# Rows of the edge tables moved from tile order to partition order inside a group, with the index arithmetic that this needs

## The chip, the cores and the metric

The kernel runs on one core of a Trainium2 chip. The metric is the device time of one launch in microseconds (us); lower is better. A profile is one execution recorded instruction by instruction.

## The reference

`x` has 100,000 rows of 128 floats. There are 25,000 edges, each with a source node, a destination node (sorted by destination), an attribute row of 128 and a weight. Four graph blocks follow each other, each as a residual with a layer norm:

```python
x = _layernorm(x + _L0_gnn_ref(x, edge_index, edge_weight, gamma, beta))   # 2 GCN layers, norm, elu
x = _layernorm(x + _L1_gnn_ref(x, edge_attr, edge_index_t, W_obj, ...))    # relu message per edge, summed by destination
x = _layernorm(x + _L2_gnn_ref(x, edge_index, W1_self, W1_neigh, ...))     # 2 SAGE layers, mean over neighbours
x = _layernorm(x + _L3_gnn_ref(x, edge_index))                             # LightGCN, degree-scaled sum
```

Every layer gathers rows by source (`x[row]`), scales them, sums them by destination (`segment_sum`) and updates the destination rows. A node without an incoming edge gets the same result as if its sums were zero.

## The kernel before, in words

Edges are padded to 25,088 = 28 groups (`NG`) of `GW` = 896 edges. A group is `G` = 7 tiles of `P` = 128 edges: the edge with number `t*P + p` sits in SBUF at partition `p`, tile `t`. A buffer of a group is 128 partitions by 896 floats, 448 KB. All products are f32.

Nodes are handled in two ways. *Dense* work computes every node as if it had no incoming edge (`Chain`, lines 281 to 467), in 448 KB pieces that are read and written with 3,584 contiguous bytes for each partition (`node_rows`). *Edge* work corrects the nodes that have incoming edges. For it the program keeps tables in DRAM with one row of 512 bytes for each edge: `src_x` (x of the source), `dst_x` (x of the destination), and `level1` to `level5`. A level table has 2 x 25,088 rows: in the first half the updated destination rows of this level, one for each edge, and in the second half (offset `EP`) what the source node is at this level if it has no incoming edge. `idx_lvl` says for each edge which of the two rows is its source: the row of the first edge of the source's own run of edges, if the source has incoming edges, or the edge's own row in the second half.

The stages, one after the other with a barrier between them:

1. Counting and indices, 0 to 210 us. GpSimd gathers `x` by source into a ring; ScalarE's and SyncE's queues store the ring to `src_x` (L847, `store_ring`).
2. Dense and source chain, 210 to 900 us. The source chain reads `src_x` as flat rows and writes the second halves of the level tables as flat rows; both with 3,584 bytes for a partition. VectorE makes the match matrices.
3. A short block that turns degrees and first edges into weights and `idx_lvl` (L1105 to L1123, `wt_dve`), VectorE with two ScalarE steps. Nothing else runs in it.
4. Six levels. Each has a *gather stage* (`gather_beside_dense` for levels 0, 1, 3, 4 and 5, `relational_beside_dense` for level 2), in which the rows are gathered by source (L1290 and L1445, GpSimd, seven indirect DMAs for a group), weighed, multiplied with the match matrix and stored as `sums`, while dense work shares the engines; and then an *update stage* (`update_rows`), which reads the sums (L1677), the carries between tiles (L1682, L1683) and the destination rows (L1686, and in levels 1 and 4 a second table at L1691), computes, and stores the next level table (L1728). Level 5 stores to `out` by indirect DMA from GpSimd (L1771).

In the shared stages the dense products and the sums take turns in four PSUM places (`Places`). Within a stage each engine has a fixed order of work, written down as due times in a plan (`Plan`, `staggered`), and waits on semaphores for what it needs. SyncE issues all the plain DMAs of a stage in its own fixed order. Four buffers (`US`) are in turn.

What the change touches is how a group's rows lie in `src_x`, `dst_x` and the level tables as seen from edges:

```python
def edge_rows(ap, g):
    return ap[bass.ds(g * GW, GW), :].rearrange("(k p) d -> p k d", p=P)
```

Row `g*GW + k*P + p` of the table is tile `k`, partition `p`; a partition's seven rows are 64 KB apart, so each plain DMA of this kind moves pieces of 512 bytes. It is used at L847 (28 stores), L1238 (28 stores of `dst_x`), L1247 (28 loads), L1410 (28 loads), L1686 (168 loads), L1691 (56 loads) and L1728 (140 stores): 476 DMAs of 448 KB. `sums`, `match`, `x`, `out` and the flat rows of the source chain lie with 3,584 bytes for a partition and are not touched. The indirect gathers move rows of 512 bytes.

Of the kernel before, what the change touches and what calls it, by code (L numbers as in the profile page):

```python
# [24 lines left out]
ALU = mybir.AluOpType  # L25
ACT = mybir.ActivationFunctionType
F32 = mybir.dt.float32
F16 = mybir.dt.float16
BF16 = mybir.dt.bfloat16
I32 = mybir.dt.int32  # L30
AX_X = mybir.AxisListType.X

P = 128
EPS = 1e-5
US = 4
G = 7
GW = G * P
# [148 lines left out]
def phase_semaphores(nc, ctx, suffix):  # L186

    used = []

    def sem(name):  # L190
        used.append(nc.alloc_semaphore(name + suffix))
        return used[-1]

    def clear():
        nc.clear_and_free_semaphores(used)
        nc.all_engine_barrier()  # L196

    ctx.callback(clear)
    return sem
# [287 lines left out]
def gnn_kernel(nc, x, src, dst, edge_attr, edge_weight, ln_gamma, ln_beta, W_obj, b_obj, W_rel,  # L487
# [3 lines left out]
    ET = -(-E // P)  # L491
    EP = ET * P
    HB = ET // 2
    NG = ET // G
# [6 lines left out]
    with ExitStack() as root:  # L501
        root.enter_context(nc.allow_non_contiguous_dma(reason="small columns and edge id blocks"))

        def sb(name, shape, dt=F32):
            return root.enter_context(nc.sbuf_tensor(name, shape, dt))
# [41 lines left out]
        idx_out = sb("idx_out", [P, ET], I32)  # L547
        edge_no = sb("edge_no", [P, ET])
        edge_no_i = sb("edge_no_i", [P, ET], I32)
        in_deg = sb("in_deg", [P, ET])  # L550
        starts = sb("starts", [P, ET])
# [29 lines left out]

        def edge_rows(ap, g):

            return ap[bass.ds(g * GW, GW), :].rearrange("(k p) d -> p k d", p=P)


        with ExitStack() as ctx:
# [3 lines left out]
            filled, pool_done = sem("filled"), sem("pool_done")  # L591
# [54 lines left out]
            @block.gpsimd  # L646
            def _(pool):
                pool.iota(ids_i[:, :, :, :], [[0, 2 * 2 * P]], base=PAD, channel_multiplier=0).then_inc(filled, 1)
                pool.memset(w_tb[:, :, :], 0.0).then_inc(filled, 1)
                pool.memset(same[:, :, :], 0.0).then_inc(filled, 1)  # L650
                pool.memset(ones3[:, :], 1.0).then_inc(filled, 1)
                pool.memset(bias3[:, :, :], 0.0).then_inc(filled, 1)
                for j in range(US):
                    pool.memset(carry_in[j][:, :, :], 0.0).then_inc(filled, 1)
                pool.memset(ones_sq[:, :], 1.0).then_inc(pool_done, 1)
                pool.memset(ident[:, :], 0.0).then_inc(pool_done, 1)
                pool.wait_ge(pool_done, 2)

                pool.affine_select(out=ident[:, :], in_=ident[:, :], compare_op=ALU.not_equal, fill=1.0, base=0,
                                   pattern=[[-1, P]], channel_multiplier=1).then_inc(pool_done, 1)  # L660

                pool.affine_select(out=upper[:, :], in_=ones_sq[:, :], compare_op=ALU.is_gt, fill=0.0, base=0,
                                   pattern=[[1, P]], channel_multiplier=-1).then_inc(pool_done, 1)
                pool.iota(iota_i[:, :], [[1, HI]], base=0, channel_multiplier=0).then_inc(pool_done, 1)
                pool.iota(edge_no_i[:, :], [[P, ET]], base=0, channel_multiplier=1).then_inc(pool_done, 1)
                pool.memset(eps_t[:, 0:1], EPS).then_inc(pool_done, 1)
                pool.memset(eps_t[:, 1:2], EPS * EPS).then_inc(pool_done, 1)

                pool.wait_ge(dve_done, 12)
                for b in range(2):  # L670
                    pool.affine_select(out=reach[:, 0, b, :], in_=reach[:, 0, b, :], compare_op=ALU.is_gt, fill=0.0,
                                       base=-b * HB, pattern=[[1, ET]], channel_multiplier=-1).then_inc(pool_done, 1)
                    pool.affine_select(out=reach[:, 1, b, :], in_=reach[:, 1, b, :], compare_op=ALU.is_gt, fill=0.0,
                                       base=b * HB, pattern=[[-1, ET]], channel_multiplier=1).then_inc(pool_done, 1)
# [111 lines left out]
        with ExitStack() as ctx:  # L786
# [57 lines left out]
            def store_ring(engine, n):  # L844

                engine.wait_ge(rows_in[n % RING], 16 * G * (n // RING + 1))
                engine.dma_start(edge_rows(src_x, n), wide(ring(n))).then_inc(rows_out[n % RING], 16)  # L847
# [248 lines left out]
        with ExitStack() as ctx:  # L1096
            sem = phase_semaphores(nc, ctx, "")

            v, a = sem("wt_dve"), sem("wt_act")
            block = ctx.enter_context(nc.Block())  # L1100
            out_src, in_src, first_src = info[:, 0, :, 2], info[:, 0, :, 1], info[:, 0, :, 0]

            @block.vector
            def _(dve):
                dve.tensor_tensor(tmp[:, 0, :], out_src, in_deg[:, :], ALU.mult).then_inc(v, 1)  # L1105
                dve.reciprocal(w_mean[:, :], in_deg[:, :]).then_inc(v, 1)
                dve.tensor_scalar(starts[:, :], starts[:, :], -float(4 * HI * LO), float(4 * HI * LO), ALU.mult,
                                  ALU.add).then_inc(v, 1)

                dve.tensor_scalar(tmp[:, 2, :], in_src, 0.5, None, ALU.is_gt).then_inc(v, 1)  # L1110
                dve.tensor_scalar(edge_no[:, :], edge_no[:, :], float(EP), None, ALU.add).then_inc(v, 1)
                dve.wait_ge(v, 5)
                dve.tensor_tensor(starts[:, :], starts[:, :], dstP[:, :], ALU.add).then_inc(v, 1)
                dve.tensor_tensor(first_src, first_src, edge_no[:, :], ALU.subtract).then_inc(v, 1)
                dve.wait_ge(v, 7)
                dve.tensor_copy(idx_out[:, :], starts[:, :]).then_inc(v, 1)
                dve.tensor_tensor(first_src, first_src, tmp[:, 2, :], ALU.mult).then_inc(v, 1)
                dve.wait_ge(v, 9)
                dve.tensor_tensor(first_src, first_src, edge_no[:, :], ALU.add).then_inc(v, 1)
                dve.wait_ge(v, 10)  # L1120
                dve.tensor_copy(idx_lvl[:, :], first_src).then_inc(v, 1)
                dve.wait_ge(a, 2)
                dve.tensor_tensor(w_gcn[:, :], tmp[:, 0, :], wP[:, :], ALU.mult).then_inc(v, 1)  # L1123

            @block.scalar
            def _(act):
                act.wait_ge(v, 1)
                act.activation(tmp[:, 0, :], tmp[:, 0, :], ACT.Ln).then_inc(a, 1)
                act.wait_ge(a, 1)
                act.activation(tmp[:, 0, :], tmp[:, 0, :], ACT.Exp, scale=-0.5).then_inc(a, 1)  # L1130
# [816 lines left out]
def build(nc, shapes):  # L1947
    args = [nc.dram_tensor(f"in_{n}_dram", s, d, kind="ExternalInput").ap() for n, s, d in shapes]
    out = nc.dram_tensor("out_0_dram", shapes[0][1], F32, kind="ExternalOutput").ap()
    gnn_kernel(nc, *args, out)  # L1950
# [16 lines left out]
```

## Time and profile before

| | us |
|---|---|
| median of 3 runs | 4099.7 (4094.15 to 4102.9) |
| the profiled execution, its own time | 4091.69 |
| its span, first to last instruction | 4090.0 |
| PE busy | 3233.0 (79%) |
| DVE busy | 2791.3 (68%) |
| ACT busy | 2406.6 (59%) |
| POOL busy | 2375.0 (58%) |
| mean of HBM traffic over the span | 191 GB/s, 780.76 MB |

PE is TensorE, DVE VectorE, ACT ScalarE, POOL GpSimd, SP SyncE. The shares are averages over stages with different limits, so a stage has to be read by itself.

### The profile page before, as it was taken

The numbers are of one execution on the slowest core, as the hardware profiler recorded it, in microseconds if no ns is written. First come the engines' busy times: TensorE is split into PE (matmuls) and PEld (weight loads), VectorE is DVE, ScalarE is ACT, GpSimd is POOL, SyncE is SP. The second block draws the span as 40 slices with busy tenths as digits, with TensorE's granted clock in tenths as the row PEclk, the third lists the DMA queues.
The fourth block names the chain that finished last, engine by engine and source line by source line (L and its number), as shares of the span: only waits on it lengthen the run. The fifth ranks groups of instructions, "written<-read, shape, count | busy, mean of one in ns | idle before, by whom it ended". The sixth has DMA issues, their size and how long they took to land. (4 is left out here: it accounts for less than half of the span.)

```text
span 4090.0 us, 67788 instructions
## 1 busy us (share of the span) xinstructions
PE 3233.0 (79%) x24692; PEld 2877.2 (70%) x24692; DVE 2791.3 (68%) x3563; ACT 2406.6 (59%) x3788; POOL 2375.0 (58%) x2125
## 2 busy tenths in 40 slices
PE   5968799968999687887869966887978878688552
PEld 5967677747777576776869965776668768577452
DVE  6958688857888566886845557786238867588431
ACT  0038699957888476775746623775548744577210
POOL 5774487736665137752256743774547742676476
PEclk9979899989999898998979988998989989899866
DMA  2353377746665675549858868554955579555541
GB/s 68 93 152 101 130 253 250 244 159 197 216 215 179 200 214 183 192 151 260 231 176 249 251 202 277 181 191 148 278 186 184 176 217 321 177 189 169 170 152 55
DMA packets 676524, 780.76 MB, mean 191 GB/s; under 512 B 73823, under 2 KB 529201, under 8 KB 676280
## 3 DMA queue, kind: packets, MB, share of 16 engines
q1 hardware_dynamic: 595320, 667.11, 50.8%
q0 software_dynamic: 62720, 101.20, 9.7%
q10 hardware_dynamic: 18240, 9.18, 0.7%
q8 instruction: 156, 2.56, 0.3%
q14 instruction: 88, 0.72, 0.1%
HBM read 467.64 MB, written 312.10 MB: 191 GB/s over the span
## 5 line engine op out<-in xcount | busy, mean ns | idle before, releaser
L1290 POOL DMA_INDIRECT ring<-level,idx_lvl x784 | 855.7, 1091 | 472.9 <-issue 329.7
L424 DVE TENSOR_REDUCE small<-buf 128x7 f32<-128x896 f32 x560 | 600.3, 1082 | 368.6 <-ACT buf L357 307.5
L290 PE MATMUL psum<-center,buf 128*128 128x128 f32 x5880 | 754.1, 285 | 92.4 <-ACT buf L352 51.6
L290 PEld LDWEIGHTS psum<-center,buf 128*128 128x128 f32 x5880 | 715.8, 199 | 158.1 <-issue 67.1
L281 PE MATMUL psum<-ident,buf 128*128 128x128 f32 x4312 | 592.0, 284 | 256.8 <-DVE buf L418 94.9
L281 PEld LDWEIGHTS psum<-ident,buf 128*128 128x128 f32 x4312 | 497.4, 146 | 319.0 <-issue 112.1
L385 ACT ACTIVATE buf<-psum,cols 128x896 f32<-128x896 f32 x560 | 593.6, 1097 | 84.3 <-PE psum L281 84.1
L357 ACT ACTIVATE buf<-psum 128x896 f32<-128x896 f32 x420 | 384.1, 918 | 271.4 <-PE psum L290 267.0
L418 DVE TENSOR_TENSOR buf<-psum,small 128x896 f32<-128x896 f32 x448 | 475.3, 1084 | 42.9 <-ACT small L377 40.5
L1912 DVE TENSOR_TENSOR buf<-psum,extra 128x896 f32<-128x896 f32 x168 | 182.5, 1086 | 259.0 <-PE psum L1787 132.7
L445 DVE SCALAR_TENSOR_TENSOR buf<-buf 128x896 f32<-128x896 f32 x252 | 271.8, 1088 | 80.8 <-ACT buf L385 77.6
L1804 PE MATMUL psum<-ident,buf 128*128 128x128 f32 x1764 | 235.7, 285 | 76.8 <-DMA buf<-level 31.7
L352 ACT COPY buf<-psum 128x896 f32<-128x896 f32 x140 | 126.8, 906 | 286.0 <-DMA extra<-in_x_dram,idx_src 199.9
L1757 POOL DMA_INDIRECT info<-node,idx_node x196 | 187.2, 955 | 180.3 <-POOLq L196 121.4
L1797 PE MATMUL psum<-center,buf 128*128 128x128 f32 x1960 | 285.0, 305 | 3.6 <-POOL buf L1748 2.8
L1804 PEld LDWEIGHTS psum<-ident,buf 128*128 128x128 f32 x1764 | 208.5, 148 | 95.8 <-DMA buf<-level 30.2
L324 PE MATMUL psum<-buf,w_use 128*128 128x512 f32 (+1 forms) x560 | 249.9, 571 | 32.4 <-ACT buf L395 29.7
L1797 PEld LDWEIGHTS psum<-center,buf 128*128 128x128 f32 x1960 | 267.8, 218 | 4.1 <-POOL buf L1748 3.1
L1787 PE MATMUL psum<-carry_in 128*128 128x128 bf16 x1176 | 104.9, 236 | 208.0 <-DVE buf L1912 95.4
L1282 POOL DMA_INDIRECT ring<-in_x_dram,idx_dst x196 | 202.8, 1035 | 99.0 <-issue 52.4
L1771 POOL DMA_INDIRECT out_dram<-buf,idx_out x196 | 192.9, 984 | 115.5 <-issue 58.9
L1923 DVE TENSOR_TENSOR buf<-psum,small 128x896 f32<-128x896 f32 x140 | 149.8, 1085 | 159.1 <-DMA out_dram<-buf,idx_out 132.4
(197 smaller groups left out, 6301.4 us busy)
## 6 DMA issues: line engine op xcount, KB each, us to landing
level<-buf SPq DMA_DIRECT2D x280, 448.0 KB, 4.0
extra<-sums SPq DMA_DIRECT2D x168, 448.0 KB, 4.4
buf<-level SPq DMA_DIRECT2D x168, 448.0 KB
sums<-extra SPq DMA_DIRECT2D x140, 448.0 KB, 4.8
buf<-in_x_dram SPq DMA_DIRECT2D x112, 448.0 KB, 4.2
out_dram<-buf SPq DMA_DIRECT2D x112, 448.0 KB, 2.5
extra<-match SPq DMA_DIRECT2D x101, 448.0 KB
ring<-match SPq DMA_DIRECT2D x39, 448.0 KB
```

The costliest lines, as they stand in the source:

```text
L281: mm = pe.transpose(ps(j)[:, t * P:(t + 1) * P], B(j, k)[:, t * P:(t + 1) * P], self.ident)
L290: mm = pe.matmul(ps(j)[:, at], B(j, k)[:, at], m, start=not bias, stop=not bias or last_of_bank(t))
L324: mm = pe.matmul(ps(j)[:, lo:hi], self.w_use[:, 2, :], B(j, 1)[:, lo:hi], start=True, stop=True)
L357: step(act.activation(B(j, 2), ps(j), ACT.Square))
L385: step(act.activation(B(j, o), ps(j), func, bias=self.cols[:, 2 + l:3 + l], scale=self.cols[:, l:l + 1]))
L418: return dve.tensor_tensor(wide(o), wide(rows), small[:, j, r, :].unsqueeze(2).to_broadcast([P, G, P]), ALU.mult)
L424: step(dve.tensor_reduce(small[:, j, 4 if last else 0, :], wide(B(j, 5 if last and not source else 2)), AX_X, ALU.add))
L445: step(dve.scalar_tensor_tensor(out=B(j, 4), in0=B(j, 2), scalar=1.0, in1=B(j, 3), op0=ALU.min, op1=ALU.add))
L1282: pool.indirect_dma_start(out=ring[:, 5 + n % 3, k * P:(k + 1) * P], out_offset=None, in_=env["x"], in_offset=bass.IndirectOffsetOnAxis(ap ...
L1290: pool.indirect_dma_start(out=rows[IN[j]][:, k * P:(k + 1) * P], out_offset=None, in_=table, in_offset=bass.IndirectOffsetOnAxis(ap=idx_lv ...
L1797: mm = pe.matmul(ps(j)[:, at], a[:, at], b, start=(n == 0 and not opened), stop=last and (not opened or last_of_bank(t)))
L1804: mm = pe.transpose(ps(j)[:, at], rows[:, at], I)
```

## The change

`edge_rows` maps row `g*GW + p*G + k` to partition `p`, tile `k`: a partition's seven rows are neighbours, and a plain DMA of a group moves 3,584 contiguous bytes for each partition. Every reader and writer of the tables goes through this function or reads them flat, and the rows' own arithmetic doesn't depend on the order. What does depend on it is `idx_lvl`: an edge's own row (`edge_no`, from an iota on GpSimd) and the row of a source's first edge (`first_src`). The second is worked out on VectorE in the block of stage 3: the edge number e = t*128 + p is split by an AND and a shift, t // 7 comes from a multiplication with 9363 and a shift by 16, and the row is 7p + t + 889*(t // 7).

```diff
         def edge_rows(ap, g):
-            return ap[bass.ds(g * GW, GW), :].rearrange("(k p) d -> p k d", p=P)
+            return ap[bass.ds(g * GW, GW), :].rearrange("(p k) d -> p k d", p=P)
...
-                pool.iota(edge_no_i[:, :], [[P, ET]], base=0, channel_multiplier=1).then_inc(pool_done, 1)
+                pool.iota(edge_no_i.rearrange("p (g k) -> p g k", k=G), [[GW, NG], [1, G]], base=0, channel_multiplier=G).then_inc(pool_done, 1)
...
+            SEVENTH = 2 ** 16 // G + 1
+            at_i = ctx.enter_context(nc.sbuf_tensor("at_i", [P, 3, ET], I32))
+            at_f = ctx.enter_context(nc.sbuf_tensor("at_f", [P, 2, ET], F32))
...
-                dve.wait_ge(v, 5)
+                dve.tensor_copy(at_i[:, 0, :], first_src).then_inc(v, 1)
+                dve.wait_ge(v, 6)
                 dve.tensor_tensor(starts[:, :], starts[:, :], dstP[:, :], ALU.add).then_inc(v, 1)
+                dve.tensor_scalar(at_i[:, 1, :], at_i[:, 0, :], P - 1, None, ALU.bitwise_and).then_inc(v, 1)
+                dve.tensor_scalar(at_i[:, 2, :], at_i[:, 0, :], P.bit_length() - 1, None, ALU.logical_shift_right
+                                  ).then_inc(v, 1)
+                dve.wait_ge(v, 9)
+                dve.tensor_copy(idx_out[:, :], starts[:, :]).then_inc(v, 1)
+                dve.tensor_copy(at_f[:, :, :], at_i[:, 1:3, :]).then_inc(v, 1)
+                dve.wait_ge(v, 11)
+                dve.scalar_tensor_tensor(out=first_src, in0=at_f[:, 0, :], scalar=float(G), in1=at_f[:, 1, :],
+                                         op0=ALU.mult, op1=ALU.add).then_inc(v, 1)
+                dve.tensor_scalar(at_f[:, 1, :], at_f[:, 1, :], float(SEVENTH), None, ALU.mult).then_inc(v, 1)
+                dve.wait_ge(v, 13)
+                dve.tensor_copy(at_i[:, 0, :], at_f[:, 1, :]).then_inc(v, 1)
+                dve.wait_ge(v, 14)
+                dve.tensor_scalar(at_i[:, 0, :], at_i[:, 0, :], 16, None, ALU.logical_shift_right).then_inc(v, 1)
+                dve.wait_ge(v, 15)
+                dve.tensor_copy(at_f[:, 0, :], at_i[:, 0, :]).then_inc(v, 1)
+                dve.wait_ge(v, 16)
+                dve.scalar_tensor_tensor(out=first_src, in0=at_f[:, 0, :], scalar=float(GW - G), in1=first_src,
+                                         op0=ALU.mult, op1=ALU.add).then_inc(v, 1)
+                dve.wait_ge(v, 17)
                 dve.tensor_tensor(first_src, first_src, edge_no[:, :], ALU.subtract).then_inc(v, 1)
-                dve.wait_ge(v, 7)
-                dve.tensor_copy(idx_out[:, :], starts[:, :]).then_inc(v, 1)
+                dve.wait_ge(v, 18)
                 dve.tensor_tensor(first_src, first_src, tmp[:, 2, :], ALU.mult).then_inc(v, 1)
```

## Rows read from the trace of the kernel before

**Rows 1.** Stretches: length, then busy us (count) of PE, PEld, DVE, ACT, POOL; clock, DMA share, GB/s.

```profile
900.00:1372.00 472.00, 396.32 (x2936) 340.10 (x2936) 356.36 (x381) 359.60 (x562) 261.30 (x224) 0.95 0.62 193
...
1530.00:1850.00 320.00, 249.56 (x1863) 222.25 (x1863) 233.80 (x254) 216.07 (x333) 214.33 (x197) 0.93 0.53 173
1850.00:2075.00 225.00, 178.84 (x1568) 167.25 (x1568) 169.80 (x167) 155.07 (x252) 58.45 (x28) 0.95 0.79 227
2075.00:2400.00 325.00, 287.22 (x2368) 271.17 (x2368) 166.06 (x187) 169.92 (x237) 191.99 (x196) 0.94 0.76 224
2400.00:2535.00 135.00, 87.36 (x784) 82.10 (x784) 113.19 (x112) 39.78 (x84) 62.39 (x66) 0.89 0.96 291
...
2850.00:3010.00 160.00, 145.04 (x812) 98.90 (x812) 30.56 (x28) 73.33 (x84) 61.91 (x66) 0.95 0.87 248
...
3318.00:3490.00 172.00, 139.88 (x1232) 130.65 (x1232) 119.30 (x112) 63.39 (x112) 64.28 (x66) 0.94 1.05 301
...
3812.00:4090.00 278.00, 125.96 (x784) 118.14 (x784) 86.92 (x84) 40.03 (x84) 192.93 (x196) 0.68 0.42 130
```

**Rows 2.** DMA queue of SyncE, 420 to 700 us: packets, MB, share of 16 engines.

```profile
q1 hardware_dynamic: 18928, 60.33, 58.4%
```

**Rows 3.** The same queue, 2030 to 2076 us (six L1728 stores).

```profile
q1 hardware_dynamic: 6145, 3.09, 21.9%
```

**Rows 4.** All DMA packets, 42 to 44 us (bias parts out and in).

```profile
DMA packets 8, 0.00 MB, mean 2 GB/s; under 512 B 4, under 2 KB 8, under 8 KB 8
```

**Rows 5.** Timeline, DVE, update stage of level 4: start us, us, instruction, [idle before].

```profile
3321.98 1.09 DVE L1912 TENSOR_TENSOR buf<-psum,extra 128x896 f32<-128x896 f32 x1 [8.38 <-PE psum L1787]
...
3340.13 1.08 DVE L1912 TENSOR_TENSOR buf<-psum,extra 128x896 f32<-128x896 f32 x1
...
3394.82 1.08 DVE L1912 TENSOR_TENSOR buf<-psum,extra 128x896 f32<-128x896 f32 x1
...
3469.84 1.08 DVE L1912 TENSOR_TENSOR buf<-psum,extra 128x896 f32<-128x896 f32 x1
```

**Rows 6.** Waits, 3340 to 3460 us: us in total, times, longest.

```profile
PE psum L1804 <- DMA second<-level: 10.9, 12, 1.2
```

**Rows 7.** Timeline, DVE, update stage of level 2.

```profile
2404.98 1.09 DVE L1912 TENSOR_TENSOR buf<-psum,extra 128x896 f32<-128x896 f32 x1 [9.27 <-DMA extra<-sums]
...
2444.68 1.08 DVE L1912 TENSOR_TENSOR buf<-psum,extra 128x896 f32<-128x896 f32 x1
...
2521.19 1.08 DVE L1912 TENSOR_TENSOR buf<-psum,extra 128x896 f32<-128x896 f32 x1
```

**Rows 8.** Timeline, SP, last DMA of two stages and first of the next.

```profile
1843.26 0.36 SPq L482 DMA_DIRECT2D out_dram<-buf  x1
1846.98 0.34 SPq L1677 DMA_DIRECT2D extra<-sums  x1
...
2076.35 0.37 SPq L1728 DMA_DIRECT2D level<-buf  x1
2080.45 0.83 SPq L476 DMA_DIRECT2D buf<-in_x_dram  x2
```

**Rows 9.** The chain that ended last, level 5's update stage: start us, us, what.

```profile
3810.00 4.56 DMA buf<-level
```

**Rows 10.** Timeline, DVE, index arithmetic at 38 us and in the weight block.

```profile
38.39 0.25 DVE L756 TENSOR_SCALAR hilo_i<-idx_node 128x196 int32<-128x196 int32 x1
...
39.19 0.57 DVE L761 CAST hilo<-hilo_i 128x784 f32<-128x784 int32 x1
...
901.27 0.25 DVE L1111 TENSOR_SCALAR edge_no<-edge_no 128x196 f32<-128x196 f32 x1
...
901.84 0.50 DVE L1114 TENSOR_TENSOR info<-info,edge_no 128x196 f32<-128x196 f32 x1
...
903.87 0.35 DVE L1123 TENSOR_TENSOR w_gcn<-tmp,wP 128x196 f32<-128x196 f32 x1
```

**Rows 11.** Waits, whole span, for the gathers by `idx_lvl`: us, times, longest.

```profile
DVE ring L1333 <- DMA ring<-level,idx_lvl: 57.6, 25, 4.6
```

More of the change, by code:

```diff
@@ L1099, in gnn_kernel @@
             v, a = sem("wt_dve"), sem("wt_act")
+            SEVENTH = 2 ** 16 // G + 1
+            assert all(t * SEVENTH >> 16 == t // G and t * SEVENTH < 2 ** 24 for t in range(ET))
+            at_i = ctx.enter_context(nc.sbuf_tensor("at_i", [P, 3, ET], I32))
+            at_f = ctx.enter_context(nc.sbuf_tensor("at_f", [P, 2, ET], F32))
             block = ctx.enter_context(nc.Block())
@@ L1114, in _ @@
+                dve.wait_ge(v, 17)
                 dve.tensor_tensor(first_src, first_src, edge_no[:, :], ALU.subtract).then_inc(v, 1)
-                dve.wait_ge(v, 7)
-                dve.tensor_copy(idx_out[:, :], starts[:, :]).then_inc(v, 1)
+                dve.wait_ge(v, 18)
                 dve.tensor_tensor(first_src, first_src, tmp[:, 2, :], ALU.mult).then_inc(v, 1)
-                dve.wait_ge(v, 9)
+                dve.wait_ge(v, 19)
                 dve.tensor_tensor(first_src, first_src, edge_no[:, :], ALU.add).then_inc(v, 1)
-                dve.wait_ge(v, 10)
+                dve.wait_ge(v, 20)
```

## The prediction

> **What bounds the kernel now.** I read the busy time by stretches first, since the stages have different limits, then the DMA queue, then the timelines of the update stages, the waits and the chain that ended last. The change moves no bytes and no work on PE, ACT and POOL; it cuts the pieces of 476 plain DMAs from 896 to 128 each. So the question in every stage is whether a plain DMA is what the last engine waits for.
>
> The gather stages are not bound by plain DMA [rows 1]: level 0's has PE at 396 of 472 us and a DMA share of 0.62, the one of level 1 (levels 3, 4 and 5 look like it) PE at 250 and POOL at 214 of 320 us at 0.53, and it has no transfer of the touched kind in its loop at all; level 2's has PE at 287 of 325 us. In the update stages the DMA share is 0.79 to 1.05, and these hold 364 of the 476 touched DMAs. Level 1's has PE at 179 and DVE at 170 of 225 us, which pass each group back and forth in a fixed order, and no engine stands for a DMA between its opening and its end; level 3's has PE busy 145 of 160 us. In level 5's POOL is busy 193 of 278 us with 196 scatters and the gaps between their issues, at a DMA share of 0.42. Level 2's settles at 4.03 us for a group (19 periods in 76.51 us) [rows 7], and DVE's four instructions per group are 113.2 us / 28 = 4.04 us of it [rows 1]: DVE is the limit there.
>
> Level 4's is the exception. Its groups come first every 4.97 us (11 periods from 3340.13 to 3394.82) and then, from 3394.82 to 3469.84, 13 periods take 75.02 us, 5.77 each [rows 5]. The work of a group is the same in both halves. In between, PE waits 10.9 us, 12 times, for `second<-level` [rows 6], the second table of the group, at a DMA share of 1.05 [rows 1]. A queue that runs behind from the start and then holds the engines is what this looks like.
>
> **What a transfer costs.** The queue's packets in the flat part of the source chain, pieces of 3,584 bytes, moved 60.33 MB in 58.4% of 280 us = 163.5 us, 369 GB/s [rows 2]. Six stores of the touched kind, alone in their stretch, moved 3.09 MB in 21.9% of 46 us = 10.07 us, 307 GB/s [rows 3]. So 448 KB (458,752 bytes) take 1.49 us in small pieces and 1.24 us in large ones: 0.25 us less for each touched DMA. Check on level 4: its group has three touched DMAs and one flat one, 3 x 1.49 + 1.24 = 5.71 us, and the period is 5.77 us. After the change it would be 4 x 1.24 + the same 0.06 = 5.02 us, just above the engines' 4.97 us.
>
> The Trainium skill, "DMA: Bandwidth & Descriptors", section Specifications, says that from 512 bytes up a transfer reaches line rate, which speaks against any gain here. By it the transfer saving would be 0 and the sum would be the added arithmetic alone. Rows 2 and 3 differ by 20%, which speaks against that rule, though they compare stores with a mix; it stays a rival below.
>
> **The change part by part.**
>
> *Level 4's second half*: 75.02 - 13 x 5.02 = -9.8 us. Bounds: 75.02 - 13 x 4.97 = 10.4 at most (then the engines set the pace), and 0 if bytes are not what holds it. I take 9.7.
>
> *Openings of the update stages.* Each queues its first four groups' loads at once and the engines wait for them. The three periods up to 3340.13 take 18.15 us in level 4 against 3 x 4.97 = 14.91 [rows 5]; eight of the twelve large loads are touched, 8 x 0.25 = 2.0 us, at most the 3.2 us of excess. I take 2.0. In level 2 the first eight periods take 39.70 us against 8 x 4.03 = 32.2 [rows 7]: up to 7.5 us, of which four touched loads make 1.0; a few of those periods are lengthened by the order in which DVE and PE start; I take 1.5. Levels 0, 1 and 3 have 4, 8 and 4 touched loads in the opening, 1, 2 and 1 us as upper bounds and 0 as lower (slow first products may hide them); I take half of each, 2.0 together. In level 5 only the first load counts, 4.56 us from issue to landing on the chain that ended last [rows 9], and one of the two transfers in it is touched: 0.25. Together 5.75 us, bounds 0 and 15.
>
> *Ends of stages.* Before a barrier the last store must land, and nothing covers it. A flat store that ends a stage is followed by the next stage's first DMA after 3.72 us, a touched one after 4.10 us [rows 8]: 0.38 us, and five update stages end so, 1.9 us; level 0's gather stage ends with two touched stores, 0.5 us. Together 2.4, bounds 0 and 3.
>
> *The index arithmetic.* Ten VectorE instructions are added in a block where DVE is the last to finish and the next stage waits behind the barrier, so their whole time is on the path. Prices: from 901.84 to 903.87 there are five steps, 0.41 us each, most of them waiting for the one before; at 38.39 four independent TENSOR_SCALARs of 0.25 us and their successor start within 0.80 us, about 0.17 us apart [rows 10]. A cast of 392 elements lies between the 0.25 us of 196 and the 0.57 us of 784. Six of the ten are steps that wait, 6 x 0.41 = 2.5, four start in the shadow of another, 4 x 0.17 = 0.7: +3.2 us. Bounds 10 x 0.17 = 1.7 and 10 x 0.5 = 5. ACT's two steps are earlier and wait for none of it. The queues behind (SP's first loads of level 0, POOL's first gather) start later by the same 3.2 us and no more.
>
> *At nothing:* the iota at the start has 196 elements as before and lies beside the loads of the ids, where DVE is idle; uncovered it would be the same length anyway. The 28 stores of `src_x` run beside POOL's gathers, which set the pace; the 28 stores and 28 loads of level 0's gather stage and the 28 loads of level 2's lie beside PE's work [rows 1]; without that cover each would give 0.25 us, 84 x 0.25 = 21 us, which is an upper edge that I don't believe since PE never stops for them in mid-stage. SP's issue is 0.36 and 0.37 us for the two kinds [rows 8], so nothing changes there unless the queue pushes back.
>
> *The gathers by `idx_lvl`* change their addresses: neighbouring partitions of a tile read rows 3,584 bytes apart where they were next to each other. Price unknown: the nearest rows are the 25 waits of 57.6 us for them [rows 11]. From below 0; from above, if each landed 1 us later, +25 us. The pieces stay 512 bytes, POOL's issue sets their pace, and I take 0.
>
> **Sum:** -9.7 - 5.75 - 2.4 + 3.2 = -14.65 us. Against the profiled execution's own 4091.69 that is 4077.0. That execution is 8.0 us below the median of the runs, 4099.7, and about as far below as the lowest run (4094.15) is; the median's level gives 4085.0.
>
> **Rivals.**
> - *A, the forecast:* -14.65, with its own bounds: largest savings 10.4 + 3.2 + 7.5 + 4 + 0.5 + 3 less 1.7 of cost = -26.9 (4073); smallest, half of level 4, 1.9 for the ends and nothing else, against 4.5 of cost = -2.3 (4097). Chance 0.62.
> - *B, level 4 is not held by bytes.* For it: level 2 carries 2 touched and 1 flat DMA in 4.03 us, 341 GB/s, more than the 4.22 us that my prices give, so the rate of rows 3 is not a hard ceiling, and what holds level 4 may be SP's fixed order of waits and issues, with latencies that don't shrink. Against: the period agrees with the prices to 0.06 us. Then -9.7 becomes about -1 and the total is -6: 4094. Chance 0.17.
> - *C, pieces of 512 bytes stay as they are or cost no more than large ones.* The DMA may be cut into the rows of the pattern, since tile and table are both written with three dimensions. Against: six rows of 256 bytes of the bias parts went out, and three rows of 512 bytes came in, with 8 packets altogether, 4 of them of 512 bytes or more [rows 4], so contiguous rows are joined: unjoined there would be nine data packets. The skill's rule of the line rate gives the same time. Total +3.2: 4102.9. Chance 0.07.
> - *D, slower: the gathers.* If a gather spread over 458 KB lands later than one inside 64 KB, DVE's weighing (L1333) starts later in four stages, and these are in order with everything behind. It decides from (14.65 + 8.2) / 25 = 0.9 us later for each of the 25 waits; at 1.2 us it is +30 - 14.65 = +15: 4115. For it: a source with incoming edges already has a scattered row, but most rows are the edge's own and lay side by side. Against: 64 KB every 1.25 us is a small load. Chance 0.07.
> - *E, more than the bounds of A:* touched transfers beside PE's work give part of their 21 us back. -35: 4065. Chance 0.07.
>
> **Chances.** A measurement of this kernel can't tell 0.2%, 8.2 us, from no change. Faster by more: most of A (0.62 x 0.85 = 0.53), E 0.07, a third of B 0.05: 0.65. Slower by more: D 0.07 and a little of C's upper cost, 0.08. Same: 0.27. The range that leaves out about 2 in 10 runs from inside E to C's time: 4068 to 4103.
>
> **What would show it.** Right: packets of the SP queue fall by about 456 x 768 = 350,000; level 4's L1912 keeps 5.0 us to its end and PE's wait for `second<-level` is nearly gone; level 4's stage is about 12 us shorter, the others' within 3 us; 4.1 us between stages becomes 3.7; the weight block grows by 3 us; the gather stages stay within 1 us. Wrong: level 4 still slows to over 5.5 us after its first half (B); packet counts stay (C); L1333 waits much more than 57.6 us for its gathers (D); level 0's or level 2's gather stage shrinks by several us (E).

## The result, and the profile after

The changed kernel took 4075.45 us (median of 4 runs, 4072.38 to 4078.42) beside 4100.97 us of the kernel before (median of 4, 4094.15 to 4102.9): ratio 0.9941, 95% interval 0.9923 to 0.9958, some 25 us. Later, on another chip and with more runs, it was 4073.75 (median of 12, 4066.82 to 4087.56) beside 4091.85 (median of 26, 4083.78 to 4105.99): ratio 0.9959, interval 0.9946 to 0.9972, that is 16.8 us with an interval of 11 to 22. The two intervals overlap. Runs of either kernel are spread over some 20 us, so a median of four fixes little, and I take the second comparison for the size. The profiled execution of the changed kernel has a span of 4073.4 us where the kernel before had 4090.0: 16.6 us less.

The lines have moved: behind the weight block each stands 25 lower (L1912 is L1937 now, L1804 L1829, L1333 L1358, L1728 L1753).

First the queues, from the page of the kernel after (packets, MB, share of 16 engines):

```profile
q1 hardware_dynamic: 245112, 667.11, 46.7%
...
q10 hardware_dynamic: 2880, 9.18, 0.6%
```

The queue of SyncE had 595,320 packets for the same 667.11 MB; 350,208 are gone. The pieces did grow.

Then the stretches of the kernel after, about where the stages now lie (columns as in [rows 1]):

```profile
900.00:1372.00 472.00, 396.49 (x2936) 340.19 (x2936) 359.62 (x392) 359.59 (x562) 261.08 (x224) 0.95 0.57 192
1535.00:1855.00 320.00, 250.86 (x1857) 223.10 (x1856) 234.02 (x254) 215.89 (x333) 216.51 (x196) 0.94 0.52 170
1855.00:2080.00 225.00, 179.31 (x1568) 167.73 (x1568) 168.92 (x167) 154.61 (x250) 58.43 (x28) 0.95 0.64 230
2080.00:2405.00 325.00, 288.35 (x2368) 272.43 (x2368) 166.86 (x188) 170.14 (x238) 193.44 (x196) 0.94 0.72 224
2405.00:2538.00 133.00, 85.97 (x784) 80.59 (x784) 113.14 (x112) 39.78 (x84) 62.25 (x66) 0.91 0.85 296
2850.00:3006.00 156.00, 144.81 (x812) 98.93 (x812) 30.57 (x28) 73.28 (x84) 60.40 (x64) 0.96 0.79 252
3320.00:3480.00 160.00, 139.16 (x1232) 130.02 (x1232) 118.91 (x112) 63.34 (x112) 62.86 (x66) 0.93 0.89 326
```

Against [rows 1] the engines are busy as before, and only the DMA share falls, in each stage with touched transfers: level 1's update stage from 0.79 to 0.64 at unchanged length, level 4's from 1.05 to 0.89 at 12 to 14 us less. A lower share of DMA shortened by much only the stage that had none to spare; level 2's and level 3's update stages gave 1 to 2 us each by the means of all profiles, further down.

Level 4's update stage in the timeline of DVE, the same four groups as in [rows 5] (first, fourth, fifteenth, last):

```profile
3323.68 1.09 DVE L1937 TENSOR_TENSOR buf<-psum,extra 128x896 f32<-128x896 f32 x1 [8.35 <-PE psum L1812]
...
3340.63 1.08 DVE L1937 TENSOR_TENSOR buf<-psum,extra 128x896 f32<-128x896 f32 x1
...
3395.19 1.08 DVE L1937 TENSOR_TENSOR buf<-psum,extra 128x896 f32<-128x896 f32 x1
...
3459.72 1.08 DVE L1937 TENSOR_TENSOR buf<-psum,extra 128x896 f32<-128x896 f32 x1
```

A period is the time from one group's instruction to the next group's. The first half is as it was (54.56 us for 11 periods, 54.69 in [rows 5]); the second takes 64.53 us where it took 75.02. Its period is 4.96 us, the engines' own, to the end, and the wait of [rows 6] is in no list any more. The opening's three periods take 16.95 us instead of 18.15, and from the last group to the next stage's first DMA it is 24.96 instead of 26.59 us. Together: 10.5 + 1.2 + 1.6 = 13.3 of the stage's 13.5 us.

Level 2's update stage, DVE, the first, ninth and last group:

```profile
2412.29 1.09 DVE L1937 TENSOR_TENSOR buf<-psum,extra 128x896 f32<-128x896 f32 x1 [9.86 <-PE psum L1812]
...
2447.23 1.08 DVE L1937 TENSOR_TENSOR buf<-psum,extra 128x896 f32<-128x896 f32 x1
...
2523.73 1.08 DVE L1937 TENSOR_TENSOR buf<-psum,extra 128x896 f32<-128x896 f32 x1
```

Beside [rows 7]: its steady part is the same (76.50 and 76.51 us), its opening 34.94 us instead of 39.70.

The end of level 1's update stage (timeline of SP, as the second pair in [rows 8]), and the same six stores as in [rows 3], 2036 to 2082 us here:

```profile
2082.60 0.33 SPq L1753 DMA_DIRECT2D level<-buf  x1
2086.19 0.82 SPq L476 DMA_DIRECT2D buf<-in_x_dram  x2
```

```profile
q1 hardware_dynamic: 1026, 3.22, 17.5%
```

4.10 us between the last store and the next stage became 3.59. The stores' packets take 17.5% of 46 = 8.05 us for 3.22 MB: 400 GB/s where [rows 3] have 307. (Six stores are issued in either window and make 2.75 MB; the rest is of a seventh, issued just before it. The rates don't depend on that.)

The weight block in the timeline of DVE:

```profile
901.73 0.26 DVE L1115 TENSOR_SCALAR edge_no<-edge_no 128x196 f32<-128x196 f32 x1
...
905.65 0.50 DVE L1140 TENSOR_TENSOR info<-info,edge_no 128x196 f32<-128x196 f32 x1
...
907.51 0.35 DVE L1148 TENSOR_TENSOR w_gcn<-tmp,wP 128x196 f32<-128x196 f32 x1
```

From the start of L1115 to the end of L1148 it is 6.13 us; [rows 10] have 2.95 for what stood there before: +3.2 us.

And the wait for the gathers by `idx_lvl`, over the whole span:

```profile
DVE ring L1358 <- DMA ring<-level,idx_lvl: 67.2, 30, 5.8
```

57.6 us in [rows 11], 67.2 here. One profile can't say whether these 10 us are the new addresses; the profiles of all runs can, further down.

### The profile page after: what moved, and what is told of

Same layout as the page of the kernel before. It is cut to its first block and busy times, and to the rows that moved or that the text cites. A ratio compares the mean times of both kernels' runs of the same rounds, so it can differ in the third digit from the quotient of the medians.

```text
span 4073.4 us, 67798 instructions
## 1 busy us (share of the span) xinstructions
PE 3232.1 (79%) x24692; PEld 2878.3 (71%) x24692; DVE 2794.1 (69%) x3573; ACT 2405.2 (59%) x3788; POOL 2367.1 (58%) x2125
## 3 DMA queue, kind: packets, MB, share of 16 engines
q1 hardware_dynamic: 245112, 667.11, 46.7%
## 5 line engine op out<-in xcount | busy, mean ns | idle before, releaser
L1937 DVE TENSOR_TENSOR buf<-psum,extra 128x896 f32<-128x896 f32 x168 | 182.5, 1086 | 253.9 <-PE psum L1812 145.4
L1829 PE MATMUL psum<-ident,buf 128*128 128x128 f32 x1764 | 236.7, 286 | 74.6 <-DMA buf<-level 29.2
L1829 PEld LDWEIGHTS psum<-ident,buf 128*128 128x128 f32 x1764 | 209.5, 149 | 93.5 <-DMA buf<-level 29.6
```

The costliest lines, as they stand in the source:

```text
L1829: mm = pe.transpose(ps(j)[:, at], rows[:, at], I)
```

## The experiments

Twelve further runs of kernels followed, in three groups of four; each group ran on one chip and shares its runs of the kernel before (medians 4093.91, 4091.85 and 4089.3 us of 27, 26 and 23 runs). Rivals B to E are the prediction's, F to H those of the expectations printed here. Several of these kernels leave out that rows be read in the order in which they were written, so their results are wrong; their transfers and waits are as said. Since runs scatter by 20 us, I read the stage that an edit touches from each profile as well: from its first SyncE DMA to that of the next stage. These lengths repeat far better than the total does.

**Level 4's update stage alone in large pieces**, in the kernel before:

```diff
-                sp.dma_start(wide(B(j, 0)), edge_rows(dst_tables[3 if level == 4 else level], US * it + j)
+                sp.dma_start(wide(B(j, 0)), load_as(dst_tables[3 if level == 4 else level], US * it + j)
...
-                    sp.dma_start(wide(second[j][:, :]), edge_rows(dst_tables[0 if level == 1 else 4], US * it + j)
+                    sp.dma_start(wide(second[j][:, :]), second_as(dst_tables[0 if level == 1 else 4], US * it + j)
...
-                    sp.dma_start(edge_rows(dst_tables[level + 1], US * it + j), wide(B(j, RESULT))
+                    sp.dma_start(store_as(dst_tables[level + 1], US * it + j), wide(B(j, RESULT))
```

where `load_as`, `second_as` and `store_as` use "(p k) d -> p k d" at level 4 and `edge_rows` elsewhere.

> The kernel before, with the three touched transfers of level 4's update stage alone in pieces of 3,584 bytes; the rows that this stage reads and writes lie in another order, everything else is as before, index arithmetic included. Theory A (the second half of level 4's update stage is held by the bytes of its four transfers per group, and 448 KB take 1.49 us in small pieces and 1.24 us in large ones): the stage is 165 to 167 us where it was 179.1, its group keeps 5.0 us to the end, the wait for second<-level is gone, and the time falls by 12 to 13.5 us against the kernel before (about 4088). Rival B (the order of SP's waits and issues holds the stage) and rival C (pieces of 512 bytes cost no more): the stage stays at 178 to 180 us and the time within 1 us of before.

Measured: 4080.22 us (8 runs), ratio 0.9966, interval 0.9952 to 0.998, 14 us less. The stage's row (as in [rows 1]):

```profile
3324.33:3487.91 163.58, 138.60 (x1232) 129.50 (x1232) 119.59 (x114) 64.08 (x114) 63.61 (x66) 0.93 0.86 319
```

163.6 us, a little under the expected 165 to 167, and 4.97 us for a group over the last 13 periods. B and C are out: the three transfers of this one stage, with nothing else of the change, give most of it.

**The reverse**, the changed kernel with these three in small pieces (the same edit with "(k p) d -> p k d").

> The changed kernel, with the three touched transfers of level 4's update stage alone back in pieces of 512 bytes; the rows that this stage reads and writes lie in another order. Theory A: the stage goes back from 165.6 to 178 to 180 us with periods of 5.8 us in its second half, and the time is 12 to 13.5 us above the changed kernel's. Rivals B and C: the stage stays within 2 us of 165.6 us, since what shortened it was something else of the change.

Measured: 4089.63 us (10 runs), ratio to the kernel before 0.9994, interval 0.9984 to 1.0004; no run of the changed kernel shares its chip. Its profile:

```profile
3316.26:3496.05 179.79, 138.50 (x1232) 129.51 (x1232) 120.02 (x114) 64.11 (x114) 64.70 (x66) 0.93 1.01 291
```

179.8 us, with the slow second half back (5.8 us), and PE waits 14.1 us, 15 times, for `second<-level` again.

**The index arithmetic and the gathers' new addresses alone**, all 476 plain transfers small:

```diff
-            return ap[bass.ds(g * GW, GW), :].rearrange("(p k) d -> p k d", p=P)
+            return ap[bass.ds(g * GW, GW), :].rearrange("(k p) d -> p k d", p=P)
```

> The changed kernel with all 476 plain transfers back in 512-byte pieces: what is left of the change is the index arithmetic and the gathers' new addresses (they read rows in another order than the tables have, so the wrong rows are weighed). Theory A: the weight block ends 3.2 us later than before, the gathers land as they did, and the time is 3 us above the kernel before: within 0.2%. Rival D (gathers whose neighbours lie 3,584 bytes apart land later): the stages of levels 1, 3, 4 and 5 that gather from the level table grow by 5 us or more in total, in this kernel and in the changed one alike. Rival: what moved in these stages between the two profiles (+4.8, -0.9, +1.9, -4.4 us) is the difference of one execution from the next, and then this profile has other signs and the sum lies near 0.

Measured: 4096.9 us (10 runs), ratio 1.0008, interval 0.9993 to 1.0022: +3 us as forecast, though the interval reaches from -3 to +9. The gather stages of levels 1, 3, 4 and 5 have 312.4, 312.8, 310.2 and 312.1 us, 2.7 more in sum than in the first profile of before. The signs (+3.1, -0.5, +0.5, -0.4) are those between the first two profiles, which is what D expects and not its rival; but the kernel before once more has the same signs (below), so it is the first profile of before that stands apart, and not the addresses.

**The arithmetic moved into cover.** In the changed kernel, the reciprocal and all the steps from `starts` to `idx_lvl` go from the weight block to the front of VectorE's program in level 0's gather stage:

```diff
+        arithmetic = index_arithmetic(nc, env, sem, ctx) if level == 0 else None
...
+            if level == 0:
+                arithmetic(dve)
             staggered(dve, N_IT, PLAN, body, rolled=False)
```

> The changed kernel, with the reciprocal and all the index arithmetic moved from the weight block to the front of VectorE's program of level 0's gather stage, where DVE has nothing to do for its first 11 us. Theory: the arithmetic was wholly on the path in the weight block (+3.2 us, and the steps that stood there before as well), and here it lies beside the first loads and products: the weight block ends at 901 to 902 us where it was 907.9, level 0's gather stage keeps its 463 us, and the time falls by about 6 us against the changed kernel. Rival: the first products wait for DVE's program after all, level 0's stage grows by as much, and the time stays the same.

Measured: 4070.38 us (6 runs), ratio to before 0.9951, interval 0.9932 to 0.997. DVE in its second profile:

```profile
901.55 0.36 DVE L1107 TENSOR_TENSOR w_gcn<-tmp,wP 128x196 f32<-128x196 f32 x1 [0.83 <-ACT tmp L1114]
902.63 1.38 DVE L1165 RECIPROCAL w_mean<-in_deg 128x196 f32<-128x196 f32 x1 [0.72 <-PEq L196]
...
910.36 0.46 DVE L1201 CAST idx_lvl<-info 128x196 int32<-128x196 f32 x1
912.93 1.09 DVE L424 TENSOR_REDUCE small<-buf 128x7 f32<-128x896 f32 x1 [2.11 <-ACT buf L357]
```

The arithmetic ends 2.1 us before the first work that DVE gets in this stage. Level 0's gather stage stays at 462.7 us. Its first load is issued at 900.3 and 902.6 us in the two profiles, against 906.1 to 910.8 (mean 908.5) in the five with the arithmetic in the block: 7.1 us earlier. Part of that is scatter of what lies ahead. SyncE's last store of the source chain and this first load enclose the weight block alone (the changed kernel, then this one's second profile):

```profile
895.27 0.33 SPq L891 DMA_DIRECT2D level<-buf  x1
908.54 1.77 SPq L476 DMA_DIRECT2D buf<-in_x_dram  x4
```

```profile
895.81 0.33 SPq L891 DMA_DIRECT2D level<-buf  x1
902.59 1.77 SPq L476 DMA_DIRECT2D buf<-in_x_dram  x4
```

13.27 us became 6.78, and 6.77 in the other profile; the kernel before has 10.08. So the arithmetic in the block costs 3.2 us, and hiding it with the reciprocal and the older steps gives 6.5.

**Both once more, on one chip.**

> The changed kernel once more, for its spread. The sum of the steps as the first pair of profiles shows them is -16.6 us (level 4's update stage -13.5, level 2's -4.7, the other four -3.5 together, the arithmetic and what lies before it +3.6, the stages that gather +1.4), while the medians of the first runs are 25.5 us apart. Theory: the true difference is 15 to 18 us and the rest was the spread of few runs (runs of the kernel before reach from 4083.6 to 4104.7 us), so this comparison gives 15 to 19 us, ratio 0.9955 to 0.9963. In the profile level 4's update stage is 165 to 167 us again, while the stages that gather differ from the first profile by up to 5 us. Rival: there is a saving of 25 us, ratio 0.994 again, and some stage that is the same in every profile of large pieces hides 8 us more.

> The changed kernel with the index arithmetic beside level 0's first loads, on the same chip as the changed kernel. Its first profile had the first load of level 0's gather stage at 900.3 us where the changed kernel's had it at 908.5, and that stage at 462.7 us. Theory: 6 to 8 us faster than the changed kernel. Rival: the start of the source chain's stages differs by more than that from run to run, and the medians lie within 3 us.

Measured: the changed kernel 0.9959 (0.9946 to 0.9972), the one with the arithmetic hidden 4068.76 us, ratio 0.9934 (0.9916 to 0.9953). The theory of 15 to 19 us for the change holds, with the medians 18 us apart; level 4's update stage is 165.9 us in the new profile, as forecast. The hidden one's median is 5.0 us lower than the changed kernel's, under the 6 to 8 expected, and the intervals overlap; the profiles show the 6.5 us, the medians alone would not prove it. It is the fastest version here, 27 us under the kernel before by its ratio.

**Store or loads?** The kernel before, with `store_as` alone large at level 4, and then with `load_as` and `second_as` alone large.

> The kernel before with only the store of level 4's update stage in large pieces (its rows are written in another order than they are read later). Theory A, each of the three touched transfers of a group costs 0.25 us more in small pieces: one third of what all three gave, the period of the second half is 5.5 us, and the stage is 179.1 - 13 x 0.25 = 176 us. Rival F, it is small stores that cost more and small loads do not: the stage is 165 to 167 us. Rival G, loads alone: the stage stays at 179 us.

> The kernel before with only the two touched loads of level 4's update stage in large pieces (they read rows in another order). Theory A: two thirds of what all three gave and the opening's 2 us, the period of the second half is 5.3 us, and the stage is 179.1 - 13 x 0.5 - 2 = 170.6 us. Rival F, it is small stores that cost more: the stage stays at 177 to 179 us. Rival G: the stage is 165 to 167 us.

Measured: store 4085.28 us (10 runs), ratio 0.9985 (0.9973 to 0.9997); loads 4079.68 us (7 runs), 0.9966 (0.9949 to 0.9983). The stage in the two profiles, store first:

```profile
3317.11:3493.17 176.06, 139.40 (x1232) 130.22 (x1232) 119.98 (x114) 64.09 (x114) 63.67 (x66) 0.92 0.97 297
```

```profile
3323.51:3490.21 166.70, 139.10 (x1232) 129.99 (x1232) 119.65 (x114) 64.08 (x114) 63.71 (x66) 0.91 0.90 313
```

The store: 176.1 us and a second half of 12 periods in 66.41 us, 5.53 each, as A said (176 and 5.5). The loads: 166.7 us, not 170.6; their period is 4.97 to the end. So rival G's number came, but the store alone gave something too: 5.50 us for a group over the last 13 periods, where five profiles in small pieces have 5.72 to 6.00 (its stage, 176.1 us, lies only 1 us under the lowest of theirs). What failed is my 0.25 us for each. The next run prices the large ones.

**A fifth large transfer** in the changed kernel (and the waits for `stored` at 32 for a group):

```diff
+                    if level == 4:
+                        sp.dma_start(edge_rows(dst_tables[0], US * it + j), wide(B(j, RESULT))
+                                     ).then_inc(stored[j], 16)
```

> The changed kernel with a fifth transfer per group in level 4's update stage: the result is stored a second time, in large pieces too, to a table that nothing reads any more. Theory A, the bytes set the pace as soon as they take longer than the engines' 4.97 us: at 369 GB/s five transfers take 6.2 us, at the 425 GB/s that four transfers in 0.87 of a 4.97 us period come to they take 5.4 us; the stage then grows from 165.6 to between 175 and 197 us, the engines keep 4.97 us for the first 10 to 20 groups and then wait. Rival B, SP's order of waits and issues sets the pace: one more issue of 0.35 us per group that SP has time for, the stage grows by under 3 us.

Measured: 4082.93 us (10 runs), ratio 0.9992 (0.9981 to 1.0003); of the change's 16.8 us only 3 are left (interval -1 to 8). The stage grew by 10 us to 175.5, and PE's wait between 3380 and 3460 us:

```profile
3312.78:3488.30 175.52, 138.76 (x1232) 129.56 (x1232) 119.94 (x114) 64.10 (x114) 63.86 (x66) 0.93 0.95 371
```

```profile
PE psum L1832 <- DMA second<-level: 10.7, 12, 1.0
```

DVE's last thirteen groups here:

```profile
3392.40 1.08 DVE L1940 TENSOR_TENSOR buf<-psum,extra 128x896 f32<-128x896 f32 x1
...
3461.37 1.08 DVE L1940 TENSOR_TENSOR buf<-psum,extra 128x896 f32<-128x896 f32 x1
```

12 periods take 68.97 us, 5.75 each: the old sickness with large pieces only, and the same wait. So a large transfer costs 5.75 / 5 = 1.15 us (399 GB/s), the small carry loads counted in. With small pieces the last 13 periods are 5.72 to 6.00 us (the 6.00 has one period of 8.5 in it), 5.80 in the mean of five profiles: (5.80 - 1.15) / 3 = about 1.55 us for a small transfer, 0.40 more than a large one. That is why two of three transfers gave nearly everything: 3 x 1.15 + 1.55 = 5.00 us is already the engines' 4.97.

Whether a small load costs more than a small store is not settled. The store alone in large pieces leaves (5.5 - 2 x 1.15) / 2 = 1.6 us for a load; the loads alone, at 4.97, leave at most 4.97 - 3 x 1.15 = 1.52 for a store. Each rests on one profile, and the small period alone varies by 0.28 us from profile to profile.

**Fewer bytes in small pieces.** The kernel before; after the first group of each slot the second table's load at level 4 brings 8 of 128 partitions (most of what is added there is old):

```diff
+                if level == 4 and not (isinstance(it, int) and it == 0):
+                    sp.dma_start(wide(second[j][0:8, :]), edge_rows(dst_tables[4], US * it + j)[0:8]
+                                 ).then_inc(second_got[j], 16)
+                elif second:
```

> The kernel before, all in small pieces, with the second table's loads of level 4's update stage cut to 8 of the 128 partitions after the first group of each slot (so most of what is added there is old). Every wait, every issue and their order stay; only bytes go, 1.4 us of the queue's time per group. Theory A: two small transfers and a flat one take 4.2 us, less than the engines' 4.97 us, so the stage is 163 to 167 us in small pieces too, with 5.0 us to its end. Rival B (order of waits and issues) and rival H (it is something about small pieces themselves, as their number of packets, and not the sum of the bytes' time): the stage stays above 172 us.

Measured: 4077.4 us (8 runs), ratio 0.9979 (0.9966 to 0.9992), and in the profile:

```profile
3326.14:3493.15 167.01, 139.41 (x1232) 130.26 (x1232) 119.65 (x114) 64.09 (x114) 64.03 (x66) 0.91 0.87 251
```

167.0 us, the upper edge of A's range, 4.96 us for a group over the last 13 periods, with every issue and wait of SP in its place. B is out. H, that the number of small pieces counts and not their bytes, is tested only in part: the load's pieces fell with its bytes, from 896 to 56, and what this shows is that the two small transfers that stay don't slow the stage when the queue has time for them.

**Level 2's update stage alone in large pieces** (the same edit as the first, at level 2).

> The kernel before with the two touched transfers of level 2's update stage alone in large pieces (rows in another order). The profiles of small pieces give this stage 137.2, 134.9, 134.7, 136.5 and 136.3 us, those of large pieces 132.6, 132.7, 133.7, 133.1 and 136.1 us. Theory A: the opening's loads come 1 to 3 us earlier, the stage is 132.5 to 134 us, and the time falls by 1 to 3 us, less than this comparison can tell. Rival: the opening's length is chance, and this stage is anywhere from 132.5 to 137.5 us.

Measured: 4087.45 us (10 runs), ratio 0.9995 (0.9986 to 1.0005). The stage is 133.4 us. Over all profiles it is 134.7 to 137.2 with small pieces (7, mean 135.9) and 132.6 to 136.1 with large ones (7, mean 133.9): 2.0 us, and the ranges overlap.

**The kernel before once more.**

> The kernel before once more, for one more profile of all small pieces. Theory A: level 4's update stage 178 to 180 us with periods of about 5.7 us in its second half; the four stages that gather from a level table differ from the first profile's 309.3, 313.3, 309.7 and 312.5 us by up to 5 us each, with either sign, as they did between the two profiles of the changed kernel.

Measured: 4097.16 us, one run. Level 4's update stage is 177.2 us, a little under the expected 178, with 5.72 us for a group in its second half. The four gather stages have 311.6, 312.1, 310.2 and 310.2 us: +2.3, -1.2, +0.5 and -2.3 against the first profile of the very same kernel, 0.7 less in sum.

## Why the prediction was right in its main step, and where it missed

The forecast was 4085.0 us and -14.65 us; measured were 4075.45 us in the first comparison and -16.8 us in the larger one. Its level was put on the median of three runs, which lay 6 to 10 us above the medians of 23 to 27 runs on the later chips.

*Level 4's second half* (-9.7): 10.5 us in the profile pair, and the mechanism is shown four times, by doing it alone, by undoing it alone, by taking bytes away and by adding bytes to large pieces. Over five profiles each, the stage is 177.2 to 180.9 us (mean 179.4) small and 163.6 to 166.2 (mean 165.3) large: -14.0, where the sum had -9.7 - 2.0 - 0.4 = -12.1. The rest is mostly the drain behind the last group, 1.6 us in the pair, of which the sum had only the last store's 0.38.

*What a transfer costs* was the wrong step in detail. [Rows 2] gave 1.24 us for a large transfer and [rows 3] 1.49 for a small one; in level 4's full queue they cost 1.15 and 1.55, so the difference is 0.40 us and not 0.25. It hardly moved the sum, since the engines' 4.97 us cut the gain off: 4 x 1.15 = 4.6 us is below them, where the forecast had 5.02. It did spoil my forecast for the loads alone, by 4 us. The check that the prediction made, 5.71 against a period of 5.77 us, therefore agreed in part by luck: a large price that was too high and a small one that was too low cancelled in it.

*Openings* (-5.75) is the term that missed most. Level 2's 4.7 us in the first pair were partly chance: by the means it is 2.0 with its end. Level 3's update stage gained 1.1, level 0's 0.3, level 1's nothing (233.6 and 233.7 us), level 5's nothing. Level 4's opening gave 1.2, not 2.0. In all some 3.5 us, and nothing for levels 0 and 1 that the profiles can tell. My guess is that there the first group's sums, a flat transfer, and the engines' own first products are what is waited for; no run tried that.

*Ends of stages* (-2.4): 0.5 us each at levels 0 and 1 (4.10 to 3.59) instead of 0.38, and 1.0 instead of 0.5 behind level 0's gather stage, where 6.51 us became 5.47. That stage is 0.8 us shorter by the means of all profiles. Right in kind, a little too small.

*Index arithmetic*: +3.2 forecast, +3.2 measured. From start to start the six steps that wait took 0.29 to 0.55 us and the four in the shadow of others 0.18 to 0.36, so the two prices of [rows 10] erred in opposite ways and met in the sum.

*The gathers* (0): held. Summed over the four stages, seven profiles with the old addresses have 1241.0 to 1250.1 us (mean 1244.4), seven with the new 1241.3 to 1248.1 (mean 1245.5). D asked for +30 from its 25 waits. But what I named as its test, the wait at L1333 and stages within 1 us, was a bad test: replicas of one kernel move each stage by 2 to 5 us, and the wait of 57.6 us lies between 45.1 and 65.1 (mean 58.6) in the seven profiles with the old addresses and between 55.0 and 73.4 (mean 61.0) in the seven with the new.

*Rivals.* B would have had level 4's second half stay above 5.5 us; it fell to 4.96, and with fewer bytes it fell without any change of SP's order. What spoke for B, level 2's steady 4.03 us, agrees with the measured prices as well: its group takes 2 x 1.55 + 1.15 = 4.25 us of the queue, at most 0.22 short for each of 28 groups, and level 4 was 0.8 us short for each and still slowed only after fifteen. C is refuted by the packets and by the stores' 307 and 400 GB/s. The Trainium skill, "DMA: Bandwidth & Descriptors", section Specifications, has line rate from 512 bytes up; here pieces of 512 bytes stayed a quarter under the rate of 3,584, so the measurement decides against that rule for this queue. E's 21 us did not come: the gather stage of level 0 gave 0.8, all of it at its end, and that of level 2 gave 0.8 (320.7 and 319.9 us by the means).

Summed by means of profiles: -14.0 (level 4) -2.0 (level 2) -1.1 (level 3) -0.3 (level 0) -0.8 -0.8 (gather stages of levels 0 and 2) +3.2 = -15.8 us, inside the interval of 11 to 22. Of the 25 us of the first comparison some 10 are left over, and no profile has a stage for them. The stretch ahead of all touched loads, up to level 0's first, ends between 904.9 and 916.3 us in seven profiles of kernels that are the same up to there, so single runs differ by as much without any cause in the change. Where they differ can be read: the source chain's first load (L888) is issued at 360.6 to 362.0 us in three profiles and at 349.8 to 354.8 in the other eleven, and from there to level 0's first load kernels that are alike take the same time within 1.3 us. Stage 1 makes the difference. PE and DVE, both shown busy without a pause there, get through fewer instructions in the three; columns as in [rows 1], first the kernel before and then the very same kernel once more:

```profile
100.00:140.00 40.00, 40.00 (x369) 40.00 (x367) 40.00 (x184) 0.00 (x0) 32.00 (x27) 1.00 0.33 89
```

```profile
100.00:140.00 40.00, 40.00 (x348) 36.09 (x346) 40.00 (x174) 0.00 (x0) 31.43 (x29) 1.00 0.33 94
```

Both kinds of profile have the full clock there (1.00), and why the engines are slower in some executions is open. All three slow ones store `src_x` in small pieces, three of eight such profiles against none of six with large pieces; so few can't say whether the change makes them rarer. That the 10 us of the first comparison were such scatter of few runs is likely, since the larger comparison has 17 and not 25; the runs concerned have no profile, so it is not shown.

## What to carry to other kernels

A faster transfer is worth what the stage falls short of: compare, stage by stage, the sum of the queue's time for one group with the engines' own period, and expect gain only where the first is longer, and only down to the second. A queue that is slightly too slow shows late (here from the fifteenth group of 28), most likely because the buffers loaded ahead hide it, so read the period at the start and at the end of a stage apart. Index arithmetic that a new layout needs should be put beside a stage's first loads, not in a block that everything waits for: the same steps cost 3.2 us in the one place and nothing that the profiles show in the other.

## What the runs showed of the hardware

Pieces of 512 bytes cost more: in a full queue 448 KB took about 1.55 us in them, loads and stores together, and 1.15 in pieces of 3,584 bytes. Stores on their own moved at 307 and 400 GB/s by their packets' time. With five large transfers for a group the core's DMA moved 405 to 418 GB/s in most slices of the stage's second two thirds. Gathers of 512-byte rows showed no difference between neighbours 512 and 3,584 bytes apart: 1244.4 and 1245.5 us in sum over four stages, with 9 us between single profiles of one kind.

A run of the same kernel differs by up to some 20 us, 0.5%, with the granted clock of all at 0.918 to 0.927. Of the 12 us between profiles ahead of level 0, nearly all lie in stage 1, where DVE finished 174 or 184 instructions in the same 40 us of one and the same kernel; the stages that gather differ by 1 to 6 us each, and level 4's update stage stays within 2.2 us of the mean of its kind. For a change of 15 us the stage's own length told more in one profile than four runs did.
